# Four graph layers on one core: VectorE's order in last-layer steps, and constant products on TensorE

## What was changed

VectorE: in an "L" step the two mask products move from right behind the two `ex` operations to behind the step's side work of the heads. TensorE: products of a constant tile (`m_st`, 128x128, with a 512-column operand) are written to a bank that nothing reads before it is started anew: seven ahead of the end of the first layer's stage, five and two around the first features, and in the steps of the table `FILL`. The wait for `s_mst` stands earlier.

```diff
+FILL = {0: 5, 1: 2}
+for g in range(T * AT_PAIR["O", OPAIRS - 1], STEPS_ALL - 5 * T):
+    if kind(g // T) or kind(g // T - 1):
+        FILL[g] = 3
+FILL[T * AT_PAIR["O", OPAIRS - 1] - 1] = 7
+for table, n in ((PROP_W, 26), (X_TR, 3), (EDGE, 5)):
+    FILL[next(g for g in table if table[g] == OPAIRS - 1)] = n
...
+            def keep_busy(bank, n):
+
+                for _ in range(n):
+                    pe.matmul(bank[:, :], m_st[:, 0, :], m_st[:, :, :].rearrange("p a k -> p (a k)"), start=True, stop=True)
+
+            pe.wait_ge(s_mst, 2)
+            keep_busy(banks[1], 7)
             for s in range(SLOTS):
                 pe.wait_ge(s_l0_ev[s], GROUPS0 * (B // 2 // SLOTS))
...
-            pe.wait_ge(s_mst, 2)
             sides(0)
+            keep_busy(banks[3], 5)
             features(0)
...
             pe.wait_ge(s_hw, 16 * (1 + HEADS))
+            keep_busy(banks[3], 2)
...
+                if g in FILL:
+                    if g >= T * AT_PAIR["H", PAIRS - 1]:
+                        pe.wait_ge(*reader7)
+                    keep_busy(banks[7] if g >= T * AT_PAIR["H", PAIRS - 1] else banks[3], FILL[g])
...
-                        for h in range(2):
-                            dve.wait_ge(h_w, 2 * a + h + 1)
-                            dve.tensor_tensor_reduce(sc[:, 2 * f + h, :], ex[:, 2 * f + h, :], A3[:, t, :], 1.0, LOWEST,
-                                                     ALU.mult, ALU.max, mx2[:, f, h:h + 1]).then_inc(h_mx, 1)
...
+                if kind(j) == "L":
+                    a = real_step(g)
+                    for h in range(2):
+                        dve.wait_ge(h_w, 2 * a + h + 1)
+                        dve.tensor_tensor_reduce(sc[:, 2 * f + h, :], ex[:, 2 * f + h, :], A3[:, t, :], 1.0, LOWEST,
+                                                 ALU.mult, ALU.max, mx2[:, f, h:h + 1]).then_inc(h_mx, 1)
```

## The computation

```python
x = _layernorm(x + _L0_gnn_ref(x, adj, ...))      # 3 steps of message passing, x is [16, 512, 64]
x = _layernorm(x + _L1_gnn_ref(x, adj, ...))      # 8 heads, then one output head (64 + 8 score pairs)
x = _layernorm(x + _L2_gnn_ref(x, adj, W))        # normalised propagation
x = _layernorm(x + _L3_gnn_ref(x, adj, ...))      # last attention

# L1, one head (and once more for the output head):
h = x @ W
s = jnp.einsum('bnd,bmd->bnm', h, h) * graph
s = jnp.where(s == 0.0, NEG_INF, s)
a = jax.nn.softmax(s, axis=2)
return jnp.einsum('bnm,bmd->bnd', a, h) + b

# L3:
e = jax.nn.leaky_relu(e_src[:, :, None] + e_dst[:, None, :], negative_slope=ALPHA)
e = adj[None, :, :] * e
attention = jax.nn.softmax(e, axis=-1)
h_prime = jnp.einsum('bij,bjd->bid', attention, h)
```

## Baseline

| what | value |
|---|---|
| median of three runs (lowest, highest) | 1482.36 us (1477.41, 1484.22) |
| profiled execution, its own time | 1485.46 us |
| span of its profile | 1483.6 us |
| PE busy | 1361.5 us, 92% |
| DVE busy | 1169.3 us, 79% |
| ACT busy | 1048.0 us, 71% |
| POOL busy | 436.2 us, 29% |
| granted TensorE clock, mean of the span | 0.959 |

### One profiled run, no edit

The page is one execution under the profiler, slowest core; times in us unless marked ns, Lnnn a source line. Parts: engine busy times, 40 slices in busy tenths (PEclk is TensorE's granted clock), DMA queues, the critical chain, the costliest instruction groups (busy, mean ns, idle before and its releaser), DMA issues. The chain is left out here.

```text
span 1483.6 us, 25488 instructions
## 1 busy us (share of the span) xinstructions
PE 1361.5 (92%) x7471; PEld 742.8 (50%) x7471; DVE 1169.3 (79%) x2615; ACT 1048.0 (71%) x2479; POOL 436.2 (29%) x1089
## 2 busy tenths in 40 slices
PE   5999889999999999999999999999999999999665
PEld 5665545455545454545454545455545554554443
DVE  3324389998898888898989898989798889986644
ACT  3212278888887887788878877888788878886533
POOL 1020034343333332343233323433234323331200
PEclk9999889999999999999999999999999999999665
DMA  8100000000000010001000100010000100010000
GB/s 148 22 1 0 0 11 20 16 23 15 16 16 22 15 30 15 8 23 30 23 9 15 37 16 16 15 33 19 8 23 12 41 9 15 16 37 15 22 8 22
DMA packets 44344, 31.27 MB, mean 21 GB/s; under 512 B 31904, under 2 KB 33440, under 8 KB 44208
## 3 DMA queue, kind: packets, MB, share of 16 engines
q1 hardware_dynamic: 42224, 28.99, 7.2%
q10 hardware_dynamic: 1984, 0.66, 0.2%
HBM read 27.24 MB, written 2.39 MB: 20 GB/s over the span
## 5 line engine op out<-in xcount | busy, mean ns | idle before, releaser
L738 ACT ACTIVATE pr<-ex,ng 128x512 f32<-128x512 f32 x576 | 411.7, 718 | 186.2 <-POOL ng L558 152.9
L1296 DVE CUSTOM_DVE_ANT_0 sc<-bank,A 128x512 f32<-128x512 f32 x576 | 373.3, 685 | 117.5 <-PE bank L930 90.0
L1345 DVE SCALAR_TENSOR_TENSOR ex<-sc 128x512 f32<-128x512 f32 x576 | 371.4, 686 | 0.0
L807 PE MATMUL bank<-ident,pr 128*128 128x128 f32 x2560 | 361.8, 286 | 5.6 <-ACT pT_all L704 5.6
L704 ACT COPY pT_all<-bank 128x512 f32<-128x512 f32 x640 | 339.8, 581 | 36.9 <-PE bank L807 36.8
L807 PEld LDWEIGHTS bank<-ident,pr 128*128 128x128 f32 x2560 | 288.6, 145 | 128.8 <-issue 105.9
L553 POOL TENSOR_SCALAR pb<-mx 128x2 f32<-128x2 f32 x288 | 139.7, 485 | 689.0 <-DVE mx L1296 655.9
L1055 PE MATMUL bank<-pT_all,xd 128*64 128x512 f32 x1024 | 264.0, 615 | 0.0
L926 PEld LDWEIGHTS bank<-x_st_all,hr 64*128 64x128 f32 x512 | 48.3, 185 | 223.7 <-issue 151.3
L926 PE MATMUL bank<-x_st_all,hr 64*128 64x512 f32 x512 | 129.0, 500 | 25.1 <-DVE mx L1296 24.9
L554 POOL TENSOR_SCALAR pn<-mx 128x2 f32<-128x2 f32 x288 | 144.6, 502 | 0.0
(11 more groups left out here) (181 smaller groups left out, 1630.3 us busy)
## 6 DMA issues: line engine op xcount, KB each, us to landing
hb<-rc_rows SPq DMA_DIRECT2D x128, 128.0 KB, 2.9
ed_bc<-ed_rows SPq DMA_DIRECT2D x16, 256.0 KB, 3.4
G<-in_x_dram SPq DMA_DIRECT2D x4, 512.0 KB, 9.6
X<-in_x_dram SPq DMA_DIRECT2D x4, 512.0 KB, 6.8
out_dram<-X SPq DMA_DIRECT2D x32, 64.0 KB, 2.0
A<-in_adj_dram SPq DMA_DIRECT2D x4, 256.0 KB, 4.7
rc_rows<-rrow SPq DMA_DIRECT2D x64, 4.0 KB
v_st_all<-in_L_gnn_Wh_dram ACTq DMA_DIRECT2D x4, 128.0 KB, 6.4
```

The lines of the kernel that those rows point to most:

```text
L738: act.activation(pr[:, 2 * f + h, :], (sc if kind(j) == "L" else ex)[:, 2 * f + h, :], ACT.Exp, bias=ng2[:, f, h:h + 1], scale=GROW if kin ...
L807: return pe.transpose(to, of, ident[0:parts, 0:parts])
L1296: dve.tensor_tensor_reduce(sc[:, 2 * f + h, :], banks[h][:, :], A[:, t, :], 1.0, LOWEST, ALU.mult, ALU.max, mx2[:, f, h:h + 1]).then_inc(h ...
L1345: dve.scalar_tensor_tensor(out=ex[:, 2 * f + h, :], in0=sc[:, 2 * f + h, :], scalar=0.0, in1=sc[:, 2 * f + h, :], op0=ALU.is_equal, op1=AL ...
```

## Measured

The edit saved 0.93% of the run time.

| what | before | after |
|---|---|---|
| median of five runs each (lowest, highest) | 1483.6 us (1477.41, 1484.22) | 1468.59 us (1466.92, 1469.87) |
| span of the profiled execution | 1483.6 us | 1466.8 us |
| PE busy | 1361.5 us, 92% | 1366.8 us, 93% |
| DVE busy | 1169.3 us, 79% | 1169.0 us, 80% |
| ACT busy | 1048.0 us, 71% | 1045.5 us, 71% |

The ratio after to before is 0.9907 with a 95% interval of 0.9887 to 0.9928: the kernel became about 14 us faster, with 11 to 17 us in the interval. The forecast was 1466 us.

What follows compares the result with a forecast made beforehand. TensorE was taken as nearly always busy at full clock mid-stream, and near the end as waiting in a dependent chain at about half clock. Terms: 14 - 3 + 2 + 3 = 16 us less, 1466 us, between 1456 and 1479 us.

Steps and rivals of the forecast that it cites:

- VectorE's move: In "L" steps, features' low part and leaky relus come 1.4 us earlier; seven "L" pairs give back about 3 us.
- Near the end: Last 110 us: constant products raise TensorE's half clock, 14 us won on the chain, 3 us lost to the products.
- the middle of the stream runs at full clock: Long middle of the stream: TensorE nearly always busy at full clock, so the change adds nothing to it there.
- The start: Start of the stream: the same clock effect of the constant products gives 2 us.
- The other side: Three products a step don't hold the clock, some 12 us on the chain, 1491 us; slower by over 0.5%: chance 0.05.

## Review

### Why the prediction was right in its sum and wrong in its terms

The forecast was 1466 us, 1456 to 1479 us, from four terms. The median is 1468.59 us, and the interval gives 11 to 17 us less than before. The direction and the size came out by luck, since two errors of the terms cancelled: the end was taken for 7 to 9 us too much, and VectorE's move for 6 to 7 us too little.

**Near the end: forecast 14 us from the clock less 3 us for the products, 11 us; measured 2 to 4 us. This step failed.** With everything else as in the change but no products near the end, the kernel took 1470.82 us, 2.2 us more than with them; with those from step 352 on, but without the 55 of steps 319 to 339, it took 1467.15 us. The clock did rise, from 0.50 to 0.53 in the stretches looked at to 0.83 to 1.00, and of 67 us at half clock between 1360 us and the last value products 10 us were left. The wrong step was to take 14 of 18 us of half-clock time to lie on the path. Busy time at a low clock is not by itself time to be won. In the last "L" pair but one the time from the first to the third step is 6.42 us at a mean clock of 0.53 and 6.42 us at 0.73, as VectorE is busy for 6.38 us of it; in the last pair it is 5.85 us at 0.50 and 5.69 us at 0.91. Ahead of it the path goes through a broadcast by DMA, 3.89 us of it. And where the clock did count, at the last sixteen value products (5.96 us, now 3.76 us), nine constant products took 2.29 us on the same path. The 55 products of steps 319 to 339 could be left out without any loss (ratio 0.9907 with and without).

**VectorE's move: forecast 3 us; measured 9.2 and 9.7 us with the move alone (two runs, ratios with intervals 0.9906 to 0.9954 and 0.9913 to 0.9956). This term was sized too small, and it is the main cause of the outcome.** The mechanism was the forecast one. In an "L" pair the two mask products (0.69 us each) stood ahead of the low part of the features, for which TensorE waited 1.7 us; now it waits 0.5 us, and the waits of this kind fell from 13.6 to 7.3 us over the kernel, to 7.4 us with the move alone. The forecast counted seven such pairs; there are five. The size was missed in two ways. Each shorter wait gives 0.9 to 1.0 us on the path, over the five pairs about 5 us, as TensorE is the engine that is busy nearly all the time there. And such a wait can be followed by a fall of the granted clock, though the forecast said that the middle of the stream runs at full clock and the change adds nothing there: in the profiled execution of before it fell to about half behind three of the five pairs, 1.6 us each. Behind the move no trace shows a fall in these places, though two of the traces with the move have one behind another wait, of 1.3 us.

How much of the 9.5 us is clock in an ordinary execution shows in part. At the same mean clock of 0.964 the kernel before had spans of 1477.0 to 1478.0 us and the one with the move alone 1470.1 to 1471.0 us, so about 7 us are not in the mean clock. The mean clock rose from 0.9625 to 0.9653, some 3 us by an estimate from the spread of the kernel before. Of the 7 us the five shorter waits explain about 5; the rest stays open. Holding the clock with products in these five waits, without the move, took all three falls away in the trace, but its median was 1480.5 us against 1480.8 us and its mean clock didn't rise.

**The start: forecast 2 us, for which it gave no row of its own; measured 1 to 5 us in the traces.** The four traces with the start's products are 2.7 to 4.6 us ahead at 548 us, the three without them 0 (before), 0.4 (the move alone) and 1.8 us (products in the five waits alone). Of this, 1.6 us are the fall of the clock near 220 us, which was absent in all four and present in all three. The medians can't tell (1470.82 us with the move and the start's products, 1471.13 and 1472.69 us with the move alone).

**The other side: products that don't hold the clock and cost 12 us.** It didn't come: with three a step the clock was at half for 10 us in all between 1360 us and the last value products, against 67 us before, and the kernel with all products and no move took 1474.63 us, 7.3 us less than before.

**The range** held the time, and the parts add up within their intervals: 9.5 us for the move and 7.3 us for all products alone, 14 us together.

### What to carry to other kernels

A low granted clock is worth something only where TensorE's own matmuls stand on the path: look for the same steps at both clocks before pricing it, and count the filling products that land on the path too. When an engine does several jobs one behind the other in a step, put first the one that another engine waits for, above all the busiest one. Here this move of two operations gave 9.2 and 9.7 us by itself, and all 134 filling products by themselves 7.3 us. And don't price by one profiled execution what comes and goes from one execution to the next; look at the clock and span of all of them.

### What the runs showed of the hardware that wasn't expected

The instructions alone don't settle whether the clock falls. Behind the same wait of 1.7 us the clock fell behind L0, L1 and L3 in one kernel, and behind L0 and L2 in the other, whose instructions in that stretch are the same. In the seven comparable traces together the clock falls thirteen times between 200 and 1360 us, each time within 2 us of the end of a TensorE wait of 1.3 to 1.7 us; 56 other waits of that length are not followed by a fall. The Trainium skill says of the first matmuls of a kernel, in "TensorE: Matmul & The Clock Gate", section "What's actually happening", that how many of them run at the low clock varies from run to run of the same kernel. The traces here agree: in their first 30 us, where the kernels are the same, between 13 (the kernel after) and 28 matmuls (the products alone) began at the low clock. They show the like in the middle of a stream, at 1.2 to 1.6 us a fall. The executions of the kernel before bear it out: in one series their spans went from 1474.9 us at a mean clock of 0.967 to 1483.7 us at 0.959, and most of the spread of its times goes along with the clock.

Transposes gain from the higher clock as matmuls do: eight of them took 1.09 us at 1.00 and 1.97 us at 0.50.
